# LayerNorm moved behind the gate products, and stores split into 120 and 5 partitions, in a graph and expert network

**Profiler page.** One profiled execution on the slowest core, in us unless ns is written; L12 is line 12 of the kernel. 1 busy time (PEld: TensorE's weight loads), 2 busy tenths in 40 slices (PEclk: granted clock), 3 DMA queues, 4 the chain that ended last, 5 costly groups with the idle time before them and its releaser, 6 DMA issues.

```text
span 3083.2 us, 49389 instructions
## 1 busy us (share of the span) xinstructions
PE 2260.8 (73%) x14349; PEld 2076.3 (67%) x14350; DVE 1929.3 (63%) x2886; ACT 933.0 (30%) x2542; POOL 2063.8 (67%) x1707
## 2 busy tenths in 40 slices
PE   0000037768999978899699994888887777799897
PEld 0000036658888878777699993777676667799897
DVE  8879976733333222366476766955554467499997
ACT  0000002220111110033466652444444411355453
POOL 5777887777777778001266654777777831488887
PEclk9999997875555555599899996989998885699999
DMA  6543345555445444122011114777777743423231
GB/s 206 152 122 94 80 112 153 154 147 138 113 115 119 113 100 114 56 81 74 28 50 56 55 59 138 195 191 194 186 197 192 190 135 113 84 65 85 63 93 35
DMA packets 341380, 358.31 MB, mean 116 GB/s; under 512 B 209280, under 2 KB 248560, under 8 KB 340997
## 3 DMA queue, kind: packets, MB, share of 16 engines
q1 hardware_dynamic: 209410, 196.62, 21.9%
q0 software_dynamic: 105984, 93.52, 13.4%
q10 hardware_dynamic: 25853, 66.46, 6.9%
HBM read 234.79 MB, written 122.74 MB: 116 GB/s over the span
## 4 chain that ended last, share of the span: by engine, by line
PE 43%; POOL 22%; issue 12%; DVE 10%; DMA 6%; SPq 5%; ACT 1%; DVEq 0%; ACTq 0%; POOLq 0%
POOL sorted L1028 17%; PE ps L2024 14%; POOL mid L1104 4%; PE ps L2173 3%; PE ps L2073 3%; PE ps L2192 2%; DMA h_in_r<-h_parts 2%; PE ps L2051 2%; PE ps L2128 2%; PE ps L2130 2%; PE ps L2129 2%; SPq L609 2%; PE ps L2150 1%; PE ps L2151 1%; PE ps L2149 1%
## 5 line engine op out<-in xcount | busy, mean ns | idle before, releaser
L2024 PE MATMUL ps<-big 128*128 128x65 f32 x2380 | 528.7, 419 | 85.5 <-issue 54.7
L2024 PEld LDWEIGHTS ps<-big 128*128 128x128 f32 x2380 | 514.0, 331 | 101.5 <-issue 100.7
L1104 POOL DMA_INDIRECT mid<-h_rows,idx_a x400 | 484.3, 1211 | 135.3 <-issue 117.0
L1405 DVE TENSOR_TENSOR big<-ps,big 128x1792 f32<-128x1792 f32 x85 | 171.5, 2020 | 204.8 <-PE ps L2024 164.0
L1028 POOL DMA_INDIRECT sorted<-yb,idx_a x200 | 239.1, 1195 | 84.0 <-issue 59.4
L1037 POOL TENSOR_TENSOR rstd<-var,neg_half 125x2 f32<-125x2 f32 (+1 forms) x75 | 64.2, 857 | 322.5 <-DVE var L1460 322.2
L1028 POOL DMA_INDIRECT sorted<-mid,idx_b x200 | 237.4, 1187 | 60.9 <-issue 60.3
L1028 POOL DMA_INDIRECT sorted<-xh,idx_b x200 | 237.3, 1187 | 61.0 <-issue 60.3
L1028 POOL DMA_INDIRECT sorted<-wk,idx_a x200 | 237.3, 1186 | 60.9 <-issue 60.6
L2173 PE MATMUL ps<-mid 125*128 125x96 f32 x1600 | 222.9, 302 | 65.4 <-issue 26.7
L2173 PEld LDWEIGHTS ps<-mid 125*128 125x128 f32 x1600 | 214.6, 216 | 77.0 <-issue 50.6
(11 more groups left out here) (335 smaller groups left out, 6376.7 us busy)
## 6 DMA issues: line engine op xcount, KB each, us to landing
h_in_r<-h_parts SPq DMA_DIRECT2D x245, 256.0 KB, 4.3
big<-sorted ACTq DMA_DIRECT2D x85, 469.0 KB, 4.0
sorted<-hT SPq DMA_DIRECT2D x73, 469.0 KB, 7.2
mid<-in_L_ffn_w SPq DMA_DIRECT2D x16, 1024.0 KB
hid_x<-hT ACTq DMA_DIRECT2D x25, 500.0 KB
mid<-hid_x SPq DMA_DIRECT2D x25, 500.0 KB, 3.4
h_parts<-h_part_r SPq DMA_DIRECT2D x25, 500.0 KB
mid<-h_rows,idx_a POOLq DMA_INDIRECT x400
```

The costliest lines, as they stand in the source:

```text
L1104: nc.gpsimd.indirect_dma_start(mg4[:, s, i, :], None, h_rows, bass.IndirectOffsetOnAxis(idx4[:, s, i:i + 1], 0)).then_inc(s_gk[s], 16)
L1405: v.tensor_tensor(node_hot[:, s % 2], lo_near.unsqueeze(1).to_broadcast([BR, GA, BR]), rows2[:, s, :, CW:CW + 1].to_broadcast([BR, GA, BR] ...
L2024: i_ = mm(banks[:, bass.ds(o_, CW)], node_hot[:, s % 2, i, :], rows2[:, s, i, 0:CW], start=False, stop=True, skip_group_check=True)
```

**Starting point.**

| what | value |
|---|---|
| time, median of 3 runs (lowest, highest) | 3088.01 us (3087.21, 3091.57) |
| profiled execution: time, span on the core | 3085.01 us, 3083.2 us |
| PE busy (matmuls) | 2260.8 us, 73% |
| VectorE (DVE) busy | 1929.3 us, 63% |
| ScalarE (ACT) busy | 933.0 us, 30% |
| GpSimd (POOL) busy | 2063.8 us, 67% |
| chain that ended last: PE, POOL, issue, DVE, DMA | 43%, 22%, 12%, 10%, 6% |

**Reference program.**

```python
def _layernorm(x, axis=-1, eps=1e-05):
    m = jnp.mean(x, axis=axis, keepdims=True)
    v = jnp.var(x, axis=axis, keepdims=True)
    return (x - m) / jnp.sqrt(v + eps)

def _L1_gnn_ref(x, W, edge_index):
    src, dst = (edge_index[0], edge_index[1])
    h = x @ W
    deg = jax.ops.segment_sum(jnp.ones_like(dst, dtype=h.dtype), dst, num_segments=N)
    deg_inv_sqrt = jnp.where(deg > 0, jax.lax.rsqrt(jnp.maximum(deg, 1)), 0.0)
    norm = deg_inv_sqrt[src] * deg_inv_sqrt[dst]
    return jax.ops.segment_sum(h[src] * norm[:, None], dst, num_segments=N)

def _L1_ffn_ref(h, gate_w, gate_b, w1, b1, w2, b2):      # T = 6250, D = 256, E = 8, F = 1024
    C = max(1, math.ceil(1.25 * T / E))
    x = h.reshape(T, D)
    probs = jax.nn.softmax(x @ gate_w + gate_b, axis=-1)
    idx = jnp.argmax(probs, axis=-1)
    prb = jnp.take_along_axis(probs, idx[:, None], axis=1)[:, 0]
    one_hot = jax.nn.one_hot(idx, E, dtype=jnp.float32)
    pos = (jnp.cumsum(one_hot, axis=0) * one_hot).sum(-1).astype(jnp.int32) - 1
    kept = pos < C
    buf = jnp.zeros((E, C, D)).at[idx, jnp.where(kept, pos, C)].set(x, mode='drop')
    hmid = jax.nn.relu(jnp.einsum('ecd,edf->ecf', buf, w1) + b1[:, None, :])
    ybuf = jnp.einsum('ecf,efd->ecd', hmid, w2) + b2[:, None, :]
    return ybuf[idx, jnp.minimum(pos, C - 1)] * (prb * kept)[:, None]

x = x + _L0_gnn_ref(_layernorm(x), edge_index, edge_attr_64, ...)   # edge sums per node, two-layer MLP
x = x + _L0_ffn_ref(_layernorm(x)[None], ...)[0]                     # the same two experts for all nodes
x = x + _L1_gnn_ref(_layernorm(x), L1_gnn_W, edge_index)
x = x + _L1_ffn_ref(_layernorm(x)[None], L1_ffn_gate_w, ...)[0]
return x                                                             # x: 6250 x 256 float32, 100000 edges
```

**Modification.** The gate's products are taken of x itself. The normalised row is (x - mean) * root, so its product with the gate's weights is (x W - mean * sum(W)) * root, and mean and root are put in on the 8 products of a node; the sums of W's columns come from a product with ones. The statistics are taken by an existing helper over five tiles at once, and the root of all nodes in one call. Stores of 125 partitions become one of 120 and one of 5. The weights of the first two experts are loaded as soon as the first group of x is updated. The gate's scratch moves to another buffer.

```diff
 ZHALF = 7
+ROW_PARTS = (slice(0, 120), slice(120, P))
+PW = 16 * len(ROW_PARTS)
...
-        gate = mid[0:P, 5120:5120 + 12 * T * E].rearrange("p (k q) -> p k q", k=12)
+        gate = big[0:P, 8240:8240 + 10 * T * E].rearrange("p (k q) -> p k q", k=10)
...
-                sp.dma_start(h_v[:, bass.ds(g * GT, GT), :], h_row).then_inc(s_hw[0], 16)
-                sp.dma_start(hp_v[:, bass.ds(g * GT, GT), :], h_part_r[:, :, :, :].bitcast(f32).rearrange("p t k d -> p t (k d)")).then_inc(s_hw[1], 16)
+                for p in ROW_PARTS:
+                    sp.dma_start(h_v[p, bass.ds(g * GT, GT), :], h_row[p]).then_inc(s_hw[0], 16)
+                    sp.dma_start(hp_v[p, bass.ds(g * GT, GT), :], h_part_r[p, :, :, :].bitcast(f32).rearrange("p t k d -> p t (k d)")).then_inc(s_hw[1], 16)
...
-                sp.dma_start(x3_v[:, n, 0:D], x[:, n, :]).then_inc(s_rows[s], 16)
-                sp.dma_start(out_v[:, n, :], x[:, n, :]).then_inc(s_base, 16)
-
-            in_turns(sp, steps, store_x3, G, 2, 3, 2)
-            sp.wait_ge(s_gate, 2)
-            with nc.allow_non_contiguous_dma(reason="three columns of the experts' rows"):
-                sp.dma_start(x3_v[:, :, D:XW], row3).then_inc(s_prob, 16)
-
-
-            def load_expert(e, s=None):
-                s = e % 2 if s is None else s
-                if isinstance(e, int) and e < 2:
-                    if e == 0:
-                        sp.wait_ge(s_gate, 4)
-                else:
-                    sp.wait_ge(s_y5, (e - 1) * QE)
+                for p in ROW_PARTS:
+                    sp.dma_start(x3_v[p, n, 0:D], x[p, n, :]).then_inc(s_rows[s], 16)
+                    sp.dma_start(out_v[p, n, :], x[p, n, :]).then_inc(s_base, 16)
+
+            def load_weights(e, s):
                 sp.dma_start(w1E[:, s], a["L1_ffn_w1"][bass.ds(e, 1)].rearrange("a (c p) f -> p (a c) f", p=128)).then_inc(s_wE[s], 16)
                 sp.dma_start(w2E[:, s], a["L1_ffn_w2"][bass.ds(e, 1)].rearrange("a (c p) d -> p (a c) d", p=128)).then_inc(s_wE[s], 16)
+
+            def load_biases(e, s):
                 with nc.allow_non_contiguous_dma(reason="a bias as a column"):
                     sp.dma_start(b1E[:, s], a["L1_ffn_b1"][bass.ds(e, 1)].rearrange("a (c p) -> p (a c)", p=128)).then_inc(s_wE[s], 16)
                 sp.dma_start(b2E[:, s], a["L1_ffn_b2"][bass.ds(e, 1)].rearrange("a d -> (a d)").partition_broadcast(P)).then_inc(s_wE[s], 16)
 
-            in_turns(sp, steps, load_expert, E, 2, 2, 2)
+            sp.wait_ge(s_upd, UPD + 1)
+            for e in range(2):
+                load_weights(e, e)
+            in_turns(sp, steps, store_x3, G, 2, 3, 2)
+            for e in range(2):
+                load_biases(e, e)
+            sp.wait_ge(s_gate, 2)
+            with nc.allow_non_contiguous_dma(reason="three columns of the experts' rows"):
+                for p in ROW_PARTS:
+                    sp.dma_start(x3_v[p, :, D:XW], row3[p]).then_inc(s_prob, 16)
+
+
+            def load_expert(e, s=None):
+                s = e % 2 if s is None else s
+                sp.wait_ge(s_y5, (e - 1) * QE)
+                load_weights(e, s)
+                load_biases(e, s)
+
+            in_turns(sp, steps, load_expert, E, 0, 2, 2, first=2)
             for s in range(2):
                 sp.wait_ge(s_sc[s], 16 * GT * QN // 2)
-            sp.wait_ge(s_base, 16 * G)
+            sp.wait_ge(s_base, PW * G)
 
...
@@ -1740,40 +1750,9 @@
             dve.wait_ge(s_upd, UPD + G)
 
 
-            def ln3_rows(g, s):
-                dve.wait_ge(s_r3, g + 1)
-                if not (isinstance(g, int) and g < 2):
-                    dve.wait_ge(s_t3, g - 1)
-                for t in range(GT):
-                    n = bass.ds(g * GT + t, 1)
-                    i_ = v.tensor_scalar(xh[:, s, t, :], x[:, n, :].rearrange("p a d -> p (a d)"),
-                                         mv[:, s, t, 0:1], row3[:, n, 1:2].rearrange("p a c -> p (a c)"),
-                                         ALU.subtract, ALU.mult)
-                i_.then_inc(s_x3, 1)
-
-            def gate_group(g, s=None):
-                fixed = isinstance(g, int)
-                s = g % 2 if s is None else s
-                settle()
-                dve.nop(nofuse=True)
-                for t in range(GT):
-                    v.bn_stats(stat[:, s, t, :], x[:, bass.ds(g * GT + t, 1), :].rearrange("p a d -> p (a d)")).then_inc(s_dve, st.up())
-                settle_fixed()
-                for t in range(GT):
-                    v.bn_aggr(mv[:, s, t, :], stat[:, s, t, :]).then_inc(s_dve, st.up())
-                settle()
-                v.tensor_scalar(var[:, s, :], mv[:, s, :, 1:2].rearrange("p t a -> p (t a)"), EPS, None, ALU.add).then_inc(s_v3, 1)
-                v.tensor_copy(row3[:, bass.ds(g * GT, GT), 0:1], mv[:, s, :, 0:1]).then_inc(s_dve, st.up())
-                if not (fixed and g == 0):
-                    ln3_rows(g - 1, 1 - s)
-
-            in_turns(dve, st, gate_group, G, 4, 3, 2)
-            ln3_rows(G - 1, (G - 1) % 2)
-            dve.wait_ge(s_l3, G)
-            v.tensor_tensor(gate3[:, 0], ps[0:P, 6, 0:T * E].rearrange("p (t e) -> p t e", t=T),
-                            gb[:, :].unsqueeze(1).to_broadcast([P, T, E]), ALU.add).then_inc(s_l3e, 1)
-            dve.wait_ge(s_l3e, 1)
-
+            in_turns(dve, st, x_stats, T // 5, 2, 0, 2)
+            v.tensor_scalar(rstd1[:, :], mv1[:, :, 1:2].rearrange("p t a -> p (t a)"), EPS, None, ALU.add).then_inc(s_v3, 1)
+            v.tensor_copy(row3[:, :, 0:1], mv1[:, :, 0:1]).then_inc(s_dve, st.up())
...
                 return r.unsqueeze(1).to_broadcast([P, T, E])
+            dve.wait_ge(s_l3, G)
+            v.tensor_copy(gate_sum, ps[0:P, 7, 0:E]).then_inc(s_dve, st.up())
+            settle()
+            tt(gate3[:, 1], row3[:, :, 0:1].to_broadcast([P, T, E]), per_expert(gate_sum), ALU.mult)
+            tt(gate3[:, 0], ps[0:P, 6, 0:T * E].rearrange("p (t e) -> p t e", t=T), gate3[:, 1], ALU.subtract)
+            dve.wait_ge(s_r3, 1)
+            tt(gate3[:, 0], gate3[:, 0], row3[:, :, 1:2].to_broadcast([P, T, E]), ALU.mult)
+            tt(gate3[:, 0], gate3[:, 0], per_expert(gb[:, :]), ALU.add)
             red(g50[:, 0, :], gate3[:, 0], ALU.max)
             v.tensor_tensor(gate3[:, 1], gate3[:, 0], per_token(0), ALU.subtract).then_inc(s_gate, 1)
...
 
             def T3(g, s):
-                pe.wait_ge(s_x3, g + 1)
+                pe.wait_ge(s_upd, UPD + g + 1)
                 if not (isinstance(g, int) and g < 2):
                     pe.wait_ge(s_t3e, g - 1)
                 for t in range(GT):
                     for c in range(2):
-                        i_ = tr(ps[:, s, c * N + t * P:c * N + (t + 1) * P], xh[:, s, t, c * 128:(c + 1) * 128], ident[0:P, 0:P])
+                        i_ = tr(ps[:, 2 + s, c * N + t * P:c * N + (t + 1) * P], x[:, g * GT + t, c * 128:(c + 1) * 128], ident[0:P, 0:P])
...
 
+            for c in range(2):
+                mm(ps[0:P, 7, 0:E], ones_all[:, :], gw[:, c, :], start=(c == 0), stop=(c == 1))
             T3(0, 0)
             for g in range(G):
                 gate_mm(g)
```

More of the change, by code:

```diff
@@ L170, in build @@
         before = sb("before", [P, P])
-        ones = sb("ones", [P, P])
+        ones_all = sb("ones", [128, P])
+        ones = ones_all[0:P, :]
         iota_f = sb("lo_iota", [128, 2 * P])
@@ L357, in build @@
         prob = row3[:, :, PROB - D]
-        tile_end = g50[:, 14, 0:E]
+        tile_end, gate_sum = g50[:, 14, 0:E], g50[:, 15, 0:E]
         from_idx = idx_a[:, :, 0:ST]
@@ L361, in build @@
         XE = -(-2 * ST * XW // 8) * 8
+        assert XE + 2 * HID2 + 8 * D <= 8240
         xe = big[0:P, 0:2 * ST * XW].rearrange("p (s t d) -> p s t d", s=2, t=ST)
@@ L424, in build @@
         s_mt = [sem(f"msg_scattered{k}") for k in range(K)]
-        s_v3, s_r3, s_x3, s_t3, s_t3e, s_l3, s_l3e = sem("ln3_var"), sem("ln3_rstd"), sem("ln3_rows"), sem("ln3_T_in_psum"), sem("ln3_T_in_sbuf"), sem("gate_in_psum"), sem("gate_in_sbuf")
+        s_v3, s_r3, s_t3, s_t3e, s_l3 = sem("ln3_var"), sem("ln3_rstd"), sem("x3_T_in_psum"), sem("x3_T_in_sbuf"), sem("gate_in_psum")
         s_gate, s_grk = sem("gate_args_probs_onehot_slots"), sem("gate_ranks_then_tokens_in_psum")
@@ L559, in _ @@
             for k in range(2):
-                sp.wait_ge(s_hw[k], 16 * G)
+                sp.wait_ge(s_hw[k], PW * G)
             def load_h(r, h, q, i, slot):
@@ L802, in h_copy @@
                     for k in range(2):
-                        act.wait_ge(s_hw[k], g * 16)
+                        act.wait_ge(s_hw[k], g * PW)
                 for t in range(GT):
@@ L932, in gate_copy @@
                 act.wait_ge(s_t3, g + 1)
-                act.activation(xTg[:, s], ps[:, s, 0:2 * N].rearrange("p (c n) -> p c n", c=2), ACT.Copy).then_inc(s_t3e, 1)
+                act.activation(xTg[:, s], ps[:, 2 + s, 0:2 * N].rearrange("p (c n) -> p c n", c=2), ACT.Copy).then_inc(s_t3e, 1)
```

(19 more changed lines are left out.)

**Outcome.** Faster: a run takes 1.0% less time than it did.

| | before | changed |
|---|---|---|
| median, lowest to highest | 3087.72 us, 3087.21 to 3091.57 (4 runs) | 3055.81 us, 3048.57 to 3059.02 (4 runs) |
| ratio, 95% interval | | 0.9895 [0.9883, 0.9908] |
| span of the profiled execution | 3083.2 us | 3056.9 us |
| first step of the edge sums after the loop (VectorE) | 1890.15 us | 1876.72 us |
| last transposes of the edge sums (PE) | 2527.9 us | 2517.1 us |

The kernel became faster by 32 us in the medians. The profiled execution of the changed kernel was the longest of its four, so its span shows 26.3 us. The table's lower rows are starts in the two traces; they say where the time went.

A forecast was written before the change was run, and what follows sets the result against it. It took slow 125-partition stores to bound the second graph layer's loop end and delay expert weights, and PE's products to end the gate: 13 + 14 = 27 us less, and a little, giving 3058 us, range 3025 to 3070.

The forecast's parts named there:

- Loop of the second graph layer: End of the loop writing the second graph layer's rows: split stores land in about 4 us, some 13 us less.
- Gate stage: From the edge sums to the first expert product: PE's transposes and 8-column products set the end; 14 us less.
- 5 - 2 + 11: Gate stage sum: 5 us of PE idling gone, 2 us of DVE operations added, 11 us less from indices to product.
- Gate products after the sums: Gate transposes and products on PE start right after the edge sums, no longer waiting for statistics: 5 us less.
- the gap: The 5 us after the edge sums with PE busy for only 1.22 us, claimed to go.
- a little: Unsized extra beyond 27 us, for gate products running at the higher PE clock.
- Operations added behind the gate: Four small DVE operations after the gate's products, claimed to add about 2 us.
- Indices to first expert product: Stores no longer hold up the experts' weights, leaving gathers and transposes: 12 us in place of 23, 11 us less.
- The clock: Gate products: PE's clock stays at 1.00 with no idling before them, some 30 us more gone; one chance in four.
- The other side: Doubled store issues fill SyncE's queue, early weights delay stores, gathers wait for both: about 3100 us; chance of slower 0.04.
- The forecast's 5 engines: A store of 125 partitions seems to use 5 of 16 DMA engines; 120 partitions should use 15.

**Why the prediction was right.**

**The main cause.** Stores of 125 partitions were slow enough to hold two stages, and as 120 and 5 they no longer do. Splitting the stores alone, in the kernel before, brought 22.6 us (3071.06 us against 3093.62), where the whole change brought 32. The gate's new algebra alone, with whole stores and the weights in their old place, brought nothing (ratio 1.0001, interval 0.9991 to 1.0011). With the stores split, and the weights in their old place in both kernels, the gate's algebra is worth 12.5 us (3058.54 us against 3071.06): only then does the gate end its stage.

**Loop of the second graph layer: 13 us forecast, 13.4 measured.** The forecast took two waits of before, 11.73 us for a store and 9.10 us for the load behind the last one, and said that a store's landing shrinks to a third, about 4 us, while one reload of 125 partitions (the sorted ends of the edges, read in the same queue) stays in the way. The first step behind the loop moved from 1890.15 to 1876.72 us; with these stores whole again and the rest changed, it came at 1892.06 us and the gain over the kernel before was 18.0 us in place of 31.4 (each against the kernel before on its own chip). The reload stood in the way as said: one wait of 8.63 us remained, and with the reload split too it was 4.53.

The waits became shorter as forecast, but that the size came out so well is in part luck. The forecast did not price two more waits for stores that lie ahead of those two: 9.68 us, now 3.26, and 8.19, now off the chain. GpSimd wrote the last group but one 7.95 us earlier than before, ahead of both waits that the forecast named, and these gave only the other 5.5 us. Chain before the change, then after it (start, length, what):

```profile
1837.90 8.19 DMA h_parts<-h_part_r
...
1849.45 9.68 DMA h_parts<-h_part_r
...
1860.88 1.28 POOL h_part_r L1071
...
1890.15 0.42 DVE ps L1655
```
```profile
1852.93 1.28 POOL h_part_r L1085
```

**Gate stage: 14 us forecast as 5 - 2 + 11, 19.1 measured in the profiled execution.** The terms:

- Gate products after the sums: 5 us forecast for the gap, and "a little", some 3 us of the forecast's 3058, for products at the higher clock. From the last transposes of the sums to the last gate product it took 66.4 us before and 55.0 after, 11.4 less. The clock's part is the mis-sized term, some 6 us when the gap's 5 are taken off: the first groups ran at the upper clock (0.99 in the 8 us window), about 1.26 us a group in place of 2.41. How many groups do so varies: this stretch took 50.3 us in another execution of the changed kernel.
- Operations added behind the gate: 2 us forecast. From last gate product to indices 43.8 us before and 45.9 after, 2.1 more.
- Indices to first expert product: 23 to 12 us forecast, 23.2 to 13.5 measured. The forecast was that the stores no longer hold up the weights, and that held: with the stores split and nothing else changed it took 13.5 us too. The early load of the weights, which the change has as well, has no part in it: with the weights loaded in their old place the kernel was 35.1 us faster than the kernel before, no less than the changed one with its 31.4 and 31.9. With whole stores of x and early weights the kernel was only 8.4 us faster; there the gathers waited until 2638.7 us for three columns queued behind the stores, while the indices stood at 2615.5.

**The clock: one chance in four that it holds.** It did not. It was 0.74 between 2520 and 2530 us and 0.50 from then to the loop's end, with PE busy throughout. That its loss is dear was right: a group took about 1.26 us at the upper clock (0.99 in the 8 us window) and 2.41 at 0.50, so that 25 groups differ by some 29 us (an estimate from these two paces), near the 30 forecast. With two wide bf16 products (500 columns, never read) put into each group the clock stayed at 1.00 and the stretch took 42.4 us in place of 50 to 55, filler included; no run held the clock without filler.

**The other side** (SyncE's queue overrun by the doubled issues) did not come: the 100 stores were issued between 2498 and 2563 us, the 50 of before between 2506 and 2619. A free issue takes about 0.3 us. These stores did not become three times as fast: the share of time in which the DMA engines were busy reached 0.72 to 0.78, not three times 0.34. SyncE's four issues of a group came about every 2.4 us then, with no long hold among them, so that the issuing may set this pace; no run shows it.

**On the engines.** The forecast's 5 engines were read from the share of 0.34, close to 5 of 16 (0.31); 15 of 16 would be 0.94. With the stores of one group alone under way the share was 0.32 in the kernel before (1839 to 1845 us, 110 GB/s) and 0.95 in the changed one (1848 to 1850 us, 289 GB/s). With the reload alone under way it was 0.31 as 125 partitions (1860 to 1865 us of the kernel before) and 0.97 as 120 and 5 (1853 to 1856 us of the first run with the split reload). So both of the forecast's numbers came out as shares of 16, for these transfers; the three columns as 125 partitions, 12 bytes a node, stood at 0.60 (2624 to 2636 us with the stores of x whole). The share does not count engines (between 2582 and 2584 us of the changed kernel it reads 1.84), and no run shows a single one. The waits agree: that of 9.68 us became 3.26, and that of 11.73 became 4.53 once the reload was split too. No run splits a store another way, say 62 and 63 partitions; that the part of 120 made the landing short, and not the splitting as such, is argued and not shown.

**What stays open.** The forecast was 30 us less in all, the medians moved by 32, and the profiled execution by 26.3: of the 13.4 and 19.1 us, 2.6 were lost within the edge sums and 3.6 in the experts' phase. That the median came so near is therefore in part chance. The experts' phase took 421.8 to 428.5 us in the executions without filler products, 436.7 in one with them, with short drops of the clock at other places each time; one trace of each kernel does not say what places them. They and the point at which the clock falls in the gate's loop fit the 10 us by which the changed kernel's runs differ (3048.57 to 3059.02), but this was only argued.

**What to carry to other kernels.**

When stores like these of 125 partitions run back to back, look at the DMA share: if it stands at a small fraction while every issue is held (0.34 here, about 2 us an issue), try one store of 120 and one of 5 (0.72 here), and do the same for loads that share their queue (0.31 and 0.97 for the reload). Before shortening a computation, ask what else must arrive at its end: here the gate's own path was worth nothing until the stores beside it were faster, and 12.5 us then. And where a stage of thin products follows one at a granted clock of 1.00 and falls to 0.50, two wide products a group that nobody reads can be cheaper than the lower clock: they took the loop from 55.0 to 42.4 us, and the whole kernel from 3050.22 to 3041.35 where the reload was split, but from 3055.4 only to 3054.43 where it was not. Time the end, not the stage.

**What the hardware showed that was not expected.**

- PE busy in 45.00 of 45.00 us with transposes and 8-column products stood at a granted clock of 0.50, right after 8 us at 0.99 of which PE was busy for 7.75; the same loop with two bf16 products of 500 columns a group stood at 1.00 for its whole length and was shorter, 42.4 us against 55.0. PE's being busy did not by itself hold the upper clock.
- A store of three columns, 12 bytes a node, took 17.93 us to land as 125 partitions, longer than eight stores of 250 KB took to be issued (2.1 us each). From 2624 to 2636 us of that kernel the DMA moved 5 GB/s. As 120 and 5 partitions, issued from 2578.90 us in the changed kernel, it was through by 2588 us: the DMA share is 0.00 from there to 2600.
- Splitting the stores in two cost the issuing engine little: about 0.3 us for a free issue, against some 2 us for each held one.
